# Interleaving the stages of several sequences in a fused four-layer kernel: an MLP beside each exchange of q and k, scan steps in every stage

**Profile.** The page is one execution under the profiler, slowest core; times in us unless marked ns, Lnnn a source line. Parts: engine busy times, 40 slices in busy tenths (PEclk is TensorE's granted clock), DMA queues, the critical chain, the costliest instruction groups (busy, mean ns, idle before and its releaser), DMA issues. The chain is left out here.

```text
span 5869.2 us, 65117 instructions
## 1 busy us (share of the span) xinstructions
PE 4248.6 (72%) x18192; PEld 2047.7 (35%) x18192; DVE 3972.2 (68%) x6552; ACT 2260.2 (39%) x3269; POOL 1690.2 (29%) x1275
## 2 busy tenths in 40 slices
PE   2577777777777777777777777777777776777877
PEld 0233324333243433324333243332434333243332
DVE  5576676767767576775766767677675767757655
ACT  2234434243443434433344342434424344332423
POOL 5342331323323142330423313233231423303200
PEclk9888778797887988888787897878979888887988
DMA  2110111101111101111101111011111111111011
GB/s 66 36 31 21 44 39 44 38 12 44 44 40 39 33 28 37 44 38 39 44 12 44 41 42 38 12 44 44 42 37 31 29 38 44 38 39 44 8 44 44
DMA packets 117068, 216.77 MB, mean 37 GB/s; under 512 B 15600, under 2 KB 87216, under 8 KB 104128
## 3 DMA queue, kind: packets, MB, share of 16 engines
q1 hardware_dynamic: 116672, 212.02, 12.9%
HBM read 118.11 MB, written 58.72 MB: 30 GB/s over the span
## 5 line engine op out<-in xcount | busy, mean ns | idle before, releaser
L1114 DVE TENSOR_REDUCE mx<-ps_u 128x2 f32<-128x1024 f32 (+3 forms) x1024 | 1004.9, 1017 | 305.9 <-PE ps_u L578 150.9
L836 ACT ACTIVATE wide<-ps_u 128x1024 f32<-128x1024 f32 (+3 forms) x1024 | 851.0, 863 | 595.1 <-PE ps_u L597 322.9
L1394 POOL TENSOR_TENSOR cs<-state,c_row 128x512 f32<-128x512 f32 x480 | 755.9, 1575 | 985.0 <-ACT c_row L767 811.6
L575 PE MATMUL ps_u<-qkT 96*128 96x512 bf16 (+3 forms) x2048 | 720.7, 436 | 306.8 <-DMA qkT<-scratch 234.6
L1007 DVE TENSOR_TENSOR_SCAN state<-decay,drive 128x512 f32<-128x512 f32 x512 | 673.0, 1345 | 133.9 <-POOL cs L1394 110.5
L1398 POOL TENSOR_TENSOR acc<-acc,cs 128x512 f32<-128x512 f32 x480 | 700.8, 1460 | 70.2 <-POOL cs L1394 64.4
L597 PE MATMUL ps_u<-qkT 99*128 99x512 bf16 (+3 forms) x2048 | 642.5, 395 | 89.1 <-DMA qkT<-m_rows 72.8
L618 PE MATMUL ps_o<-wide,v_strip 128*32 128x512 f32 (+3 forms) x4096 | 506.6, 570 | 20.8 <-ACT wide L836 10.5
L1373 POOL TENSOR_SCALAR ve<-mv 128x4 f32<-128x4 f32 x80 | 18.8, 235 | 1648.3 <-DVE mv L1018 1648.3
L575 PEld LDWEIGHTS ps_u<-qkT 96*128 96x128 bf16 x2048 | 208.4, 114 | 707.0 <-issue 299.3
L546 PE MATMUL ps_b<-bc_parts,pick 96*128 96x512 bf16 x512 | 230.2, 450 | 253.7 <-DVE drive L995 194.9
(11 more groups left out here) (197 smaller groups left out, 6534.5 us busy)
## 6 DMA issues: line engine op xcount, KB each, us to landing
qkT<-scratch SPq DMA_DIRECT2D x384, 256.0 KB, 5.0
scratch<-wide SPq DMA_DIRECT2D x128, 384.0 KB, 4.6
fT<-pv SPq DMA_DIRECT2D x128, 128.0 KB, 2.8
zt<-pv SPq DMA_DIRECT2D x128, 128.0 KB, 2.8
x_tok<-in_x SPq DMA_DIRECT2D x16, 512.0 KB, 3.6
out<-base SPq DMA_DIRECT2D x16, 512.0 KB, 3.0
qkT<-m_rows SPq DMA_DIRECT2D x384, 4.0 KB
w_exp<-in_w_exp SPq DMA_DIRECT2D x1, 2048.0 KB
```

The costliest lines, as they stand in the source:

```text
L575: mm = pe.matmul(bank[:, j, 0:n], qT[0:KQK, h, qt * P:(qt + 1) * P], kT[0:KQK, h, 0:n], start=True, stop=bool(l))
L836: act.activation(prob[i % 2][:, u, :, 0:n], bank[:, :, 0:n], ACT.Exp, scale=QK_SCALE).then_inc(g.evac["main", "act"], 1)
L1114: dve.tensor_reduce(mx[:, qt, h:h + 2], bank[:, :, 0:n], AX.X, ALU.max).then_inc(g.evac["main", "dve"], 1)
L1394: pool.tensor_tensor(dst, state[half][:], c_row[n % 2][:], ALU.mult).then_inc(state_used, 1)
```

**Starting point.**

| | before |
|---|---|
| time, median of 3 runs (lowest, highest) | 5866.02 us (5856.14, 5866.74) |
| profiled execution: own time, span | 5870.97 us, 5869.2 us |
| PE (TensorE) busy | 4248.6 us, 72% |
| DVE (VectorE) busy | 3972.2 us, 68% |
| ACT (ScalarE) busy | 2260.2 us, 39% |
| POOL (GpSimd) busy | 1690.2 us, 29% |
| mean granted TensorE clock | 0.837 of full speed |
| bytes moved by DMA | 216.77 MB, mean 37 GB/s |

**Task.**

```python
h = softplus(layernorm(x, ln1_w))
delta, Bm, Cm = split(h @ W_dbc.T, [64, 80]);  delta = softplus(delta @ W_dt.T + b_dt)
# 16 scans: s[t] = exp(delta*A)[t] * s[t-1] + (delta*h*B)[t];  y = sum over n of s*C
h = h + y + h * Dp
x = layernorm(x + h + gelu(layernorm(h, ln2_w) @ W_fc.T) @ W_proj.T)        # 256 -> 1024 -> 256
a = layernorm(x, g1, b1);  x2 = x + softmax(mask(q k^T / 4)) v @ wo.T        # 16 heads of 16, causal
h2 = layernorm(x2, g2, b2); x = layernorm(x + x2 + sum over top-2 of 8 experts(gate * h2 @ expert.T))
x = layernorm(x + softmax(q k^T / 4) v @ Wo + bo)                            # q, k, v, o with LoRA, no mask
hidden = x @ W1 + b1;  q = hidden + c * w_imag * sin(theta + 0.1 * hidden)
out = layernorm(x + relu(q) @ W2 + b2)                                       # 256 -> 1024 -> 256
```

**Modification.** One iteration now handles up to four sequences: the attentions and experts of s, the end of s-1 (output product of the second attention, its norm, the sine MLP), scan steps 2 to 15 and the GELU MLP of s+1, and the first part of the scan of s+2 with its steps 0 and 1. After q and k of the first attention PE does the output product and the sine MLP of s-1, and only then the first row maxima of s; after q and k of the second, the scan's output and the GELU MLP of s+1. The MLP tiles go into a new ring of 4 tiles, `ring`, whose first two also hold the transposed input of the attentions; `turn` moves to `pv` and `zt`. The scan steps are spread: 3 beside q and k of the first attention, 2 in the sine MLP, 3 in the slots of the first attention, 4 in the experts, 2 beside the second q and k, and 2 in the slots of the second attention. The final norm of s-1 goes behind the first 12 row maxima of the first attention, and the norms that close the first layer of s+1 go into slots 1, 3 and 5 of the second attention. The next input is loaded right behind the second exchange. v is written in two evacuations where it took four, and the bias of the sine layer's residual is added by POOL. In the loop's first and last iterations the bank counts come from `ran` instead of skipped counts.

```diff
--- before.py
+++ after.py
@@ -48,11 +48,13 @@
...
-N_DVE_STEP, N_DVE_SSM, N_DVE_MLP = 110, 17, 19
-LN_PER_SEQ = 5
-LN_MLP, LN_IN0, LN_MOE, LN_IN1, LN_UP = range(LN_PER_SEQ)
-SCANS = (8, 8)
-BEFORE = (0, 2)
...
+RING = 4
+
+SCAN_A1, SCAN_IN0, SCAN_SINE, SCAN_A0, SCAN_MOE, SCAN_IN1 = (0, 1), (2, 3, 4), (5, 6), (7, 8, 9), (10, 11, 12, 13), (14, 15)
+SLOT_OF = {0: 4, 1: 9, 7: 2, 8: 6, 9: 10}
 
...
+        ring = sb("ring", [P, RING, L])
+        inT = ring[:, 0:KD, :]
...
         qkT = sb("qkT", [P, 2, H, L], BF16)
         qT, kT = qkT[:, 0, :, :], qkT[:, 1, :, :]
-        shared = qT.rearrange("p h t -> p (h t)").bitcast(F32).rearrange("p (a t) -> p a t", t=L)
...
-        combine2 = sb("combine2", [P, T, E])
-        hid = [shared[:, 0 + k, :] for k in range(DEEP)]
-        turn = [shared[:, DEEP + k, :] for k in range(DEEP)]
-        near = [shared[:, 2 * DEEP + k, :] for k in range(2)]
...
+                    if l and more:
+
+                        sp.wait_ge(x_used, used)
+                        load_x(seq + 2)
                     move_m(seq, l, 0)
                     move_m(seq, l, 1)
...
+            def gelu_mlp(nx, n2):
+
+                transpose_tok(nx, xn, "mT", lambda: pe.wait_ge(front_ready, nx * T + T))
+                g.wait_evac(pe, nx, f"mT{KD - 1}")
+                extra = {} if n2 is None else {3: lambda: ssm_in(n2, 0), 4: lambda: ssm_in(n2, 1), 7: lambda: ssm_dbc(n2),
+                                               8: lambda: ssm_dt(n2, 0), 9: lambda: ssm_dt(n2, 1)}
+                mlp(nx, "fc", w_fc, gT, "proj", w_proj, lambda m: g.wait_evac(pe, nx, f"fc{m}"), extra, 2)
+
+            def sine_mlp(it, prev, ssm, opening=None):
+                transpose_tok(it, base, "upT", lambda: pe.wait_ge(tok_ready[LN_UP], prev * T + T))
+                if opening is not None:
+                    opening()
+                g.wait_evac(pe, it, f"upT{KD - 1}")
+                extra = {} if ssm is None else {1: lambda: ssm_row(ssm, SCAN_SINE[0], "b"), 3: lambda: ssm_row(ssm, SCAN_SINE[0], "c"),
+                                                5: lambda: ssm_row(ssm, SCAN_SINE[1], "b"), 7: lambda: ssm_row(ssm, SCAN_SINE[1], "c")}
+                mlp(it, "up", w_up, fT, "down", w_down, lambda m: pe.wait_ge(wide_ready, prev * KF + m + 1), extra, 3)
...
+            def main(seq, prev, nx, n2):
+                it = seq + 1
+                a, d, e = SCAN_IN0, SCAN_MOE, SCAN_IN1
+
+                def row(n, name):
+                    return (lambda: ssm_row(nx, n, name)) if nx is not None else (lambda: None)
+
+                products(seq, 0, w0, row(a[0], "b"), row(a[0], "c"))
+                row(a[1], "b")()
                 if prev is not None:
-                    sine_mlp(seq, prev, more)
+                    out_product(prev, 1, w1, it)
+                token_out(it, "v0_", w0["v"], inT)
+                row(a[1], "c")()
+                row(a[2], "b")()
+                if prev is not None:
+                    sine_mlp(it, prev, nx, row(a[2], "c"))
                 else:
...
+                    row(a[2], "c")()
+                    for n in SCAN_SINE:
+                        ssm_rows(nx, n)
+                attention(seq, 0, nx, SCAN_A0)
+                row(d[0], "b")()
+                out_product(seq, 0, w0, it)
+                row(d[0], "c")()
+                row(d[1], "b")()
+                transpose_tok(it, xn, "moeT", lambda: pe.wait_ge(tok_ready[LN_MOE], seq * T + T))
+                bank = g.wait_free(pe, it, "router0")
+                g.wait_evac(pe, it, f"moeT{KD - 1}")
+                for t in range(T):
+                    for k in range(KD):
+                        mm = pe.matmul(bank[:, t * E:(t + 1) * E], fT[:, k, t * P:(t + 1) * P], w_router[:, k, :],
+                                       start=(k == 0), stop=(k == KD - 1))
+                mm.then_inc(g.filled["main"], 1)
+                row(d[1], "c")()
+                for t in range(T):
+                    for e2 in range(E // 2):
+                        bank = g.wait_free(pe, it, f"moe{t * E // 2 + e2}")
+                        for k in range(KD):
+                            mm = pe.matmul(bank[:], fT[:, k, t * P:(t + 1) * P], w_exp[:, k, e2 * 2 * D:(e2 + 1) * 2 * D],
+                                           start=(k == 0), stop=(k == KD - 1))
                         mm.then_inc(g.filled["main"], 1)
...
+                    if t == 0:
+                        row(d[2], "b")()
+                    if t == 1:
+                        row(d[2], "c")()
+                        row(d[3], "b")()
+                    if t == 2:
+                        row(d[3], "c")()
+                row(e[0], "b")()
+                row(e[0], "c")()
+                products(seq, 1, w1, row(e[1], "b"), row(e[1], "c"))
+                if nx is not None:
+                    for k in range(T // 2):
+                        scan_out(nx, k)
+                token_out(it, "v1_", w1["v"], inT)
+                if nx is not None:
+                    gelu_mlp(nx, n2)
+                attention(seq, 1, n2, SCAN_A1)
 
 
             pe.wait_ge(w_loaded, 16 * NWEIGHT)
@@ -727,19 +775,19 @@
...
+            def gelu_mlp(nx, n2):
+                evac_affine(nx, "mT", gT, V_LN2, None)
                 for m in range(KF):
...
+            def sine_mlp(it, prev, ssm, opening=None):
+                evac_affine(it, "upT", fT, None, None)
+                if opening is not None:
+                    opening()
                 for m in range(KF):
-                    bank = g.wait_filled(act, seq, f"up{m}")
-                    if m >= DEEP:
-                        act.wait_ge(wide_ready, prev * KF + m - DEEP + 1)
-                    act.activation(hid[m % DEEP], bank[:], ACT.Identity, bias=fvec[:, W_B1, m:m + 1])
+                    bank = g.wait_filled(act, it, f"up{m}")
+                    wait_past(act, q_ready, prev * KF + m - DEEP + 1 if m >= DEEP else 0)
+                    act.activation(ring[:, m % RING, :], bank[:], ACT.Identity, bias=fvec[:, W_B1, m:m + 1])
                     act.activation(turn[m % DEEP], bank[:], ACT.Identity, bias=theta[:, m:m + 1],
                                    scale=0.1 * INV_2PI).then_inc(g.evac["main", "act"], 1)
                     if m:
                         sine_of(prev, m - 1)
+                    if ssm is not None and m in (2, 6):
+                        ssm_decay(ssm, SCAN_SINE[m // 4])
+                    if ssm is not None and m in (4, 7):
+                        ssm_c_row(ssm, SCAN_SINE[m // 4 - 1] if m == 4 else SCAN_SINE[1])
                 sine_of(prev, KF - 1)
+
...
@@ -1142,18 +1218,13 @@
                     row_max(k)
                 for i in range(NSLOT + 1):
                     if ssm is not None:
...
+                        for n in steps:
+                            if i == SLOT_OF[n] + 1:
+                                ssm_drive(ssm, n)
+                            elif i == SLOT_OF[n] + 2:
+                                ssm_scan(ssm, n)
+                    for job in beside.get(i, ()):
+                        job()
                     for k in (2 * i + MAX_LEAD, 2 * i + 1 + MAX_LEAD):
...
+            def sine_mlp(it, prev, beside):
+
+
                 for m in range(KF + 1):
                     if m < KF:
-                        g.wait_evac(dve, seq, f"up{m}")
-                        if m >= 2:
-                            dve.wait_ge(near_ready, prev * KF + m - 1)
-                        mstep(dve.tensor_scalar(near[m % 2], turn[m % DEEP], ROUND, -ROUND, ALU.add, ALU.add))
+                        g.wait_evac(dve, it, f"up{m}")
+                        if m:
+                            dve.wait_ge(near_ready, prev * KF + m)
+                        mstep(dve.tensor_scalar(near, turn[m % DEEP], ROUND, -ROUND, ALU.add, ALU.add))
                         mstep.wait()
-                        dve.tensor_tensor(turn[m % DEEP], turn[m % DEEP], near[m % 2], ALU.subtract).then_inc(near_ready, 1)
+                        dve.tensor_tensor(turn[m % DEEP], turn[m % DEEP], near, ALU.subtract).then_inc(near_ready, 1)
                     if m:
                         k = m - 1
                         dve.wait_ge(sine_ready, prev * KF + m)
-                        dve.scalar_tensor_tensor(hid[k % DEEP], turn[k % DEEP], amp[:, k:k + 1], hid[k % DEEP],
+                        dve.scalar_tensor_tensor(ring[:, k % RING, :], turn[k % DEEP], amp[:, k:k + 1], ring[:, k % RING, :],
                                                  ALU.mult, ALU.add).then_inc(q_ready, 1)
                         dve.wait_ge(q_ready, prev * KF + m)
-                        dve.tensor_scalar(wide[:, k, :], hid[k % DEEP], 0.0, None, ALU.max).then_inc(wide_ready, 1)
+                        dve.tensor_scalar(ring[:, k % RING, :], ring[:, k % RING, :], 0.0, None, ALU.max).then_inc(wide_ready, 1)
...
+            def gelu_front(nx, n2):
+
+                front_norm(nx)
```

(172 more changed lines are left out.)

550 lines of the change are left out of this document (260 added, 290 removed).

**Predicted.** Neither PE nor DVE full: q and k loads bound the exchanges, DVE comes closest in the attentions. 21 + 8 + 16 - 5 - 10 = 30 us an iteration, 450 us over 15, or 5416 us; predicted 5410, range 5180 to 5680.

**After the run.** Run time went up by 2.1%.

The changed kernel takes 5991.9 us (median of 4 runs, 5985.5 to 5995.0) against 5866.4 us: ratio 1.0206, 95% interval 1.0184 to 1.0227. It is slower by about 125 us, clear of the spread of the runs, where 5410 us had been forecast.

The account below looks back on a forecast made before the run.

Parts of the forecast that it names:

- The exchange bounds its stage, and the change takes it off the path: In the two exchanges (46 us) the load of q and k sets the end, PE busy 22.3 us; MLP work fills them.
- The exchange is filled with MLP work, 21 us off an iteration: Exchanges: the 23.7 us in which PE idles come off, less 3 us for first row maxima now standing alone: 21 us.
- the end of the second attention goes beside q and k, 8 us off: End of second attention with its norm (20 us, PE busy 11.1) comes beside the next q and k: 8 us off.
- the chain before the GELU MLP costs 10 us back: Before the GELU MLP, scan output, sum and norm are exposed, and x of s+2 arrives behind the exchange: 10 us back.
- The attentions lose 9 of 14 scan steps, 16 us off: Attentions (125 us): DVE loses 36 us, receives some 15, needs 86; PE becomes the bound near 105 to 110: 16 us off.
- The experts with four steps more cost 5 us: Experts receive four scan steps; DVE idles for 21.6 of 53 us there, not always where they fall: 5 us back.
- The strongest way to end slower: In-order scan steps outside attentions wait for POOL and ACT, delaying others 3 us for each of 11: about 5950 us; slower 0.08.

**Why the prediction was wrong.**

**Main cause.** The MLPs were put behind q and k so that they would run while q and k travel through DRAM (the exchange). But each MLP has a chain of small steps ahead of it, through DVE, POOL, ScalarE and PE, that takes at least as long as the exchange. For the GELU MLP it is the last scan sum, the scan's output, a sum and a norm: 25.4 us from the end of q and k to its first product, with PE idle for 16.4. For the sine MLP it is the output product of the previous sequence's attention and a norm, with three scan steps between them: 23.0 us, PE idle for 9.4. Before, those chains ran in the last slots of an attention and beside the start of an MLP, and PE already waited for the one ahead of the GELU MLP, 208 us over the run. After, they run beside the exchange, and the MLPs come after both, so PE idles for 91.7 us of an iteration where it idled for 91.4, and nothing pays for the 9.4 us by which its busy time grew at a lower clock. With the scan ended earlier, so that its output and norm fell between the halves of q and k, the stretch before the GELU MLP went from 25.4 to 11.3 us and the kernel from 5991.9 to 5849.4 us. That is 143 us, more than the whole loss of 125.

This explains the loss, but not all of the 580 us between forecast and result: 5849.4 us is still 440 us above the 5410 us forecast. In that run an iteration took as long as in the kernel before, 355 us. The attentions' slots were 12 us shorter and the stretches of exchange, chains and ends 7 us, but the MLPs took 8 us more, the experts 5, q and k 4 and the first row maxima 2.5.

The prediction, point by point:

- **The exchange bounds its stage, and the change takes it off the path: right.** PE waited 234.6 us for the loads before and 8.9 us after. Loading q and k of the first exchange twice added 272 us to the kernel before and 2 us to the changed one.
- **The exchange is filled with MLP work, 21 us off an iteration; the end of the second attention goes beside q and k, 8 us off; the chain before the GELU MLP costs 10 us back: wrong, and the step that failed.** Together that is 19 us off an iteration. Measured, the stretches of exchange, chains and ends went from 45.5 to 54.1 us, 8.6 us on. The sum took the idle time of PE in the exchange as time that an MLP would use. It did not ask when the MLP could begin. The chain of 10 us was listed as a cost apart from the gain, when it lay in the same interval as the gain and decided it, and the chain before the sine MLP was not in the sum at all. The 21 us were also too many by themselves. They were the 23.7 us in which PE idled in two windows, less 3; but those windows held the row maxima too, and PE's wait for the loads was 234.6 us over 16 sequences, 14.7 us each. Most of the rest of the idle time lay in the row maxima and stayed there: they took 28.3 us before and 30.7 after. The end of the second attention did get shorter, but by 5 us (about 10.5 to 5.7) and not 8.
- **The attentions lose 9 of 14 scan steps, 16 us off: right in size.** They lost 16.3 us (60.8 to 52.0 and 70.3 to 62.9), and DVE was busy there for 85 us, 86 forecast. PE, which was to become the bound, was busy for 96 of the 115 us.
- **The experts with four steps more cost 5 us: right.** They and the stretch in front of them took 4.4 us more.
- **What the sum left out: 13 us.** The MLPs took 6.3 us more, most of it in the sine MLP (41.5 to 45.9 us). With its two scan steps moved into the first attention it took 37.6 us, less than before, and the kernel 5922.5 us. q and k took 4.3 us more, at a lower clock. The first row maxima took 2.4 us more.
- **The strongest way to end slower, about 5950 us and given a chance of 0.08 in all: in-order scan steps outside the attentions hold up splits, norms and expert sums by 3 us each, with the input's load behind them. Near in time, and partly in kind.** The last sums of the scan did hold up the norm. The load of the next input did not matter much: DVE waited for it for 25.7 us in the whole run.

**What slows the sine MLP.** Some of DVE's operations there run longer when POOL works at the same time, as in this pair of the kernel after, POOL's bias of the residual and DVE's product of the sine:

```profile
2812.64 2.79 POOL L1563 TENSOR_TENSOR base<-base,rowv 128x1024 f32<-128x1024 f32 x1
```

```profile
2813.15 2.82 DVE L1249 SCALAR_TENSOR_TENSOR ring<-pv,amp,ring 128x512 f32<-128x512 f32 x1
```

The DVE operation has a median of 0.75 us; this one ends at 2815.97 us, 0.54 us after POOL's. Over the whole run, the kernel before and then the kernel after:

```profile
L1179 DVE SCALAR_TENSOR_TENSOR qkT<-qkT,amp 128x512 f32<-128x512 f32 x128 | 95.6, 747 | 12.6 <-ACT qkT L892 12.6
```

```profile
L1249 DVE SCALAR_TENSOR_TENSOR ring<-pv,amp,ring 128x512 f32<-128x512 f32 x96 | 127.0, 1323 | 11.4 <-ACT pv L971 11.4
```

747 ns became 1323 ns, while POOL, idle for most of the sine MLP before (busy for 3.8 us), is now busy for 24.9 us there. With the two scan steps moved away POOL is busy for 13.0 us, and the mean is 1038 ns. The Trainium skill, page "SBUF — State Buffer", section "SBUF: two separate sides", says that DVE and GpSimd share one pair of ports under an exclusive lock, and that a DVE operation with two SBUF inputs waits for a GpSimd operation that reads SBUF until it ends. By that rule this operation should wait for POOL's end, and the trace agrees.

The exponentials of the scan steps also stand between the sines, and the changes of function load tables. Loads at the line of the decays, before (once in the run) and after:

```profile
L762 ACT ACT_TABLE_LOAD x1 | 1.3, 1283 | 0.0
```

```profile
L810 ACT ACT_TABLE_LOAD x30 | 38.5, 1283 | 0.5
```

At the line of the sine they went from 16 to 44. With the two steps out of the sine MLP the two counts are 2 and 16, DVE was busy for 25.1 us there against 37.6, and the MLP took 8.4 us less. How much of the 8.4 us is POOL, how much the tables and how much the clock was not separated. The clock is no small rival: the kernel before has no scan step in its sine MLP, and this took 39.4 us at a granted clock of 1.00 and 46.1 us at 0.85:

```profile
1634.98:1674.37 39.39, 31.83 (x103) 18.72 (x103) 29.75 (x65) 16.00 (x25) 3.84 (x4) 1.00 0.00 0
2338.99:2385.06 46.07, 38.49 (x103) 22.02 (x103) 29.82 (x65) 15.88 (x25) 3.84 (x4) 0.85 0.00 0
```

The changed kernel's 45.9 us were at 0.83. So what is shown is that the two steps cost 8.4 us where they stand, and not that they alone made the MLP longer than before.

**The clock.** q and k of the first attention used to come right behind the sine MLP. In the iteration shown PE had been busy for 8.7 of the 10 us before them, and all of their 7.1 us ran at the granted clock of 1.00, 2.4 GHz. After the change they come behind the end of the second attention, in which PE idles for 3.9 of 5.7 us; the mean granted clock over them is 0.78, a mix of 1.2 and 2.4 GHz, and they take 9.4 us. This is part of the 9.4 us by which PE's busy time grew for the same matmuls, and that growth is nearly the whole 9.7 us by which an iteration got longer. With the scan ended earlier PE was idle for 7.2 us less of an iteration and busy for 2.5 us less, but still for 7 us more than in the kernel before.

**What to carry to other kernels.**

Before work is put into a wait, look when that work can begin: follow its inputs back through every small step on every engine, and lay that chain over the wait. If the chain is as long as the wait, the wait only changes its name. And count as gain only the wait itself (here 14.7 us), not all the idle time of the stage around it (23.7 us). Work that is to fill a gap must have its inputs done before the gap opens, which here meant ending the scan one stage earlier. An engine with room in one stage (POOL in an MLP) can still slow the engine that sets that stage's pace.

**What the runs showed of the hardware.**

- Loads of an exchange beside it did not slow the GELU MLP: at a granted clock of 0.95 it took 33.8 us with a DMA share of 0.29, and 33.95 us with none.
- The granted clock did: without loads the same MLP took 32.3 us at 1.00 and 33.95 us at 0.95, and the kernel before's sine MLP 39.4 us at 1.00 and 46.1 us at 0.85.
- One DVE operation of 0.75 us took 2.82 us when POOL began an operation of 2.79 us half a microsecond ahead of it; means over the run rose from 747 to 1323 ns.
- Two scan steps are 8.1 us of DVE's work. In the first attention's slots the step from 3 to 5 cost 3.8 us, and the step from 5 to 7 another 12.6 us.
